# Bias-row transfers moved within the start of an eight-core transformer block, and the step orders of its first third rewritten

## What was changed

- The loads of the context (`cin`) and of the bias rows move from SyncE's queue to ScalarE's, ahead of everything else there; a small load (`touch`) that ScalarE issued goes away, with the wait for it at the end.
- `store_rows` writes 4 copies of the 8 rows and not 16, so that each copy is read by 32 partitions and not 8. It moves to behind the loads of `k 0` and `k 1`; the loads `k 2`, `k 3`, `q 0`, `v 0` and others now stand behind it. `row 0` stands behind `k 5`.
- GpSimd does `rows` first; the two halves of the first low part go to VectorE, and so does that of `k 3`; key columns come earlier.
- TensorE's fillers go from 6 and 4 to 9 and 3; `context` comes behind `l0_keys` and `l0_values`; steps between `scores 1` and `values 1` swap places. ScalarE's and VectorE's lists follow. Behind `values 2` all lists are as before.

```diff
-COPIES = 16
+COPIES = 4
 "tensor":
-        fill 6, context, l0_keys, fill 4, l0_values, l0_queries 0, l0_queries 1, k 0, l0_scores 0, l0_scores
-        1, k 1, k 2, k 3, l0_transposes 0, l0_transposes 1, k 4, l0_out 0, l0_out 1, k 5, k 6, k 7, norm_out
-        0 0, norm_out 0 1, v 0, v 1, q 0, q 1, v 2, scores 0, q 2, scores 1, q 3, v 3, k 8, scores 2,
-        transposes 0, v 4, values 0, q 4, k 9, q 5, scores 3, transposes 1, v 5, v 6, q 6, q 7, scores 4,
-        transposes 2, values 1, k 10, transposes 3, scores 5, v 7, values 2, outputs 0, outputs 1,
+        fill 9, l0_keys, l0_values, context, fill 3, l0_queries 0, l0_queries 1, k 0, l0_scores 0,
+        l0_scores 1, k 1, k 2, k 3, l0_transposes 0, l0_transposes 1, k 4, l0_out 0, l0_out 1, k 5,
+        k 6, k 7, norm_out 0 0, norm_out 0 1, v 0, v 1, q 0, q 1, v 2, scores 0, q 2, scores 1, q 3,
+        v 3, k 8, transposes 0, scores 2, v 4, q 4, k 9, scores 3, transposes 1, q 5, v 5, v 6,
+        scores 4, values 0, transposes 2, q 6, q 7, k 10, values 1, transposes 3, scores 5, v 7,
...
 "scalar":
-        context, l0_keys, split_hi first 0, l0_values, l0_queries 0, l0_queries 1, split_hi first 1, k 0,
-        split_hi k 1, l0_exps 0, k 1, l0_exps 1, split_hi k 2, k 2, l0_transposes 0, split_hi k 3,
-        l0_transposes 1, k 3, k 4, split_hi v 0, k 5, k 6, split_hi q 0, k 7, norm_hi 0 0, norm_hi 0 1,
+        l0_keys, context, split_hi first 0, l0_values, l0_queries 0, l0_queries 1, split_hi first 1,
+        k 0, split_hi k 1, l0_exps 0, k 1, l0_exps 1, split_hi k 2, k 2, split_hi k 3, l0_transposes
+        0, l0_transposes 1, k 3, k 4, split_hi v 0, k 5, k 6, split_hi q 0, k 7, split_hi q 1,
...
 "vector":
-        context, l0_keys, l0_queries 0, l0_queries 1, l0_max 0, l0_max 1, split_lo k 1, l0_norm 0, l0_norm
-        1, split_lo k 2, l0_out 0, stats 0 0, l0_out 1, stats 0 1, xn 0 0, split_lo v 0, xn 0 1, norm_out 0
+        l0_keys, context, split_lo first 0, l0_queries 0, l0_queries 1, split_lo first 1, l0_max 0,
+        l0_max 1, split_lo k 1, l0_norm 0, l0_norm 1, split_lo k 2, split_lo k 3, l0_out 0, stats 0
+        0, l0_out 1, stats 0 1, xn 0 0, xn 0 1, split_lo v 0, norm_out 0 0, norm_out 0 1, v 0,
...
 "gpsimd":
-        split_lo first 0, rows, split_lo first 1, bq, split_lo k 3, rstd 0 0, rstd 0 1, split_lo q 0,
-        split_lo v 1, key_column 0, key_column 1, key_column 2, split_lo k 5, key_column 3, key_column 4,
+        rows, key_column 0, bq, key_column 1, rstd 0 0, rstd 0 1, key_column 2, key_column 3,
+        split_lo q 0, split_lo v 1, split_lo q 1, split_lo v 2, key_column 4, key_column 5, split_lo
...
 "sync":
-        ctx, l0w, first, x, rows, load k 0, load k 1, load k 2, prm, store_rows, load k 3, load v 0, load q
-        0, load v 1, row 0, load q 1, load k 4, load k 5, row 1, load v 2, load q 2, load q 3, load v 3, row
-        2, load k 6, load o 0, load v 4, load q 4, row 3, load o 2, load o 3, load v 5, load o 1, load q 5,
+        l0w, first, x, load k 0, load k 1, store_rows, load k 2, load k 3, load q 0, prm, load v 0,
+        load q 1, load k 4, load v 1, load k 5, row 0, load v 2, load q 2, row 1, load q 3, load v
+        3, row 2, load k 6, load o 0, load v 4, load q 4, row 3, load o 2, load o 3, load v 5, load
...
             def _(act):
-                act.dma_start(touch[:, :], w_all[1, 0, :, 0:16]).then_inc(touched, 16)
+                act.dma_start(cin[:, :, :], ctx_in.rearrange("b p d -> p b d")).then_inc(in_loaded["ctx"], 16)
+                act.dma_start(bias_rows, rows_all.rearrange("s (t f) -> s t f", t=2)).then_inc(in_loaded["rows"], 16)
```

More of the change, by code:

```diff
@@ L80 @@
[L80 to L88, removed]
-    "scalar": """
-        context, l0_keys, split_hi first 0, l0_values, l0_queries 0, l0_queries 1, split_hi first 1, k 0,
-        split_hi k 1, l0_exps 0, k 1, l0_exps 1, split_hi k 2, k 2, l0_transposes 0, split_hi k 3,
-        l0_transposes 1, k 3, k 4, split_hi v 0, k 5, k 6, split_hi q 0, k 7, norm_hi 0 0, norm_hi 0 1,
[L93 to L105, removed]
@@ L106 @@
-    "vector": """
-        context, l0_keys, l0_queries 0, l0_queries 1, l0_max 0, l0_max 1, split_lo k 1, l0_norm 0, l0_norm
-        1, split_lo k 2, l0_out 0, stats 0 0, l0_out 1, stats 0 1, xn 0 0, split_lo v 0, xn 0 1, norm_out 0
[L109 to L121, removed]
@@ L122 @@
-    "gpsimd": """
-        split_lo first 0, rows, split_lo first 1, bq, split_lo k 3, rstd 0 0, rstd 0 1, split_lo q 0,
-        split_lo v 1, key_column 0, key_column 1, key_column 2, split_lo k 5, key_column 3, key_column 4,
[L125 to L129, removed]
@@ L130 @@
-    "sync": """
-        ctx, l0w, first, x, rows, load k 0, load k 1, load k 2, prm, store_rows, load k 3, load v 0, load q
-        0, load v 1, row 0, load q 1, load k 4, load k 5, row 1, load v 2, load q 2, load q 3, load v 3, row
-        2, load k 6, load o 0, load v 4, load q 4, row 3, load o 2, load o 3, load v 5, load o 1, load q 5,
-        row 4, row 5, bo, load o 6, load q 6, load k 7, row 6, load o 4, load v 6, load v 7, load q 7, row
-        7, load o 5, load o 7, load v 9, load v 8, fc1w""",
+        fill 9, l0_keys, l0_values, context, fill 3, l0_queries 0, l0_queries 1, k 0, l0_scores 0,
@@ new lines @@
+        l0_scores 1, k 1, k 2, k 3, l0_transposes 0, l0_transposes 1, k 4, l0_out 0, l0_out 1, k 5,
+        k 6, k 7, norm_out 0 0, norm_out 0 1, v 0, v 1, q 0, q 1, v 2, scores 0, q 2, scores 1, q 3,
+        v 3, k 8, transposes 0, scores 2, v 4, q 4, k 9, scores 3, transposes 1, q 5, v 5, v 6,
+        scores 4, values 0, transposes 2, q 6, q 7, k 10, values 1, transposes 3, scores 5, v 7,
+        values 2, outputs 0, outputs 1, transposes 4, scores 6, values 3, v 8, v 9, transposes 5,
+        scores 7, outputs 2, values 4, outputs 3, values 5, transposes 6, k 11, values 6, transposes
@@ new lines @@
+        7, outputs 4, values 7, outputs 5, outputs 6, v 10, outputs 7, k 12, norm_out 1 0, k 13,
+        norm_out 1 1, v 11, k 14, q 8, q 9, q 10, scores 8, k 15, q 11, scores 9, q 12, transposes
+        8, scores 10, q 13, v 12, transposes 9, scores 11, values 8, q 14, q 15, values 9,
+        transposes 10, scores 12, v 13, values 10, scores 13, transposes 11, outputs 8, values 11,
+        transposes 12, outputs 9, scores 14, v 14, outputs 10, scores 15, values 12, transposes 13,
+        outputs 11, values 13, transposes 14, v 15, outputs 12, values 14, transposes 15, outputs
@@ new lines @@
+        13, values 15, outputs 14, norm_out 2 0, outputs 15, fc1 0 0, fc1 0 1, norm_out 2 1, fc2 0 0
+        0, fc2 0 0 1, fc1 1 0, fc1 1 1, fc2 0 1 0, fc2 0 1 1, fc2 1 0 0, fc2 1 0 1, fc2 1 1 0, fc2 1
+        1 1""",
+    "scalar": """
+        l0_keys, context, split_hi first 0, l0_values, l0_queries 0, l0_queries 1, split_hi first 1,
+        k 0, split_hi k 1, l0_exps 0, k 1, l0_exps 1, split_hi k 2, k 2, split_hi k 3, l0_transposes
+        0, l0_transposes 1, k 3, k 4, split_hi v 0, k 5, k 6, split_hi q 0, k 7, split_hi q 1,
+        norm_hi 0 0, norm_hi 0 1, split_hi v 1, split_hi v 2, split_hi k 4, split_hi q 2, exps 0,
+        norm 0, exps 1, split_hi q 3, k 8, norm 1, split_hi k 5, split_hi v 3, exps 2, transposes 0,
+        k 9, split_hi o 0, exps 3, transposes 1, split_hi q 4, norm 2, split_hi o 2, split_hi k 6,
+        split_hi v 4, transposes 2, norm 3, exps 4, transposes 3, ctx_hi 0, ctx_hi 1, exps 5, norm
+        4, norm 5, split_hi o 1, transposes 4, k 10, split_hi v 5, exps 6, ctx_hi 2, split_hi q 5,
+        split_hi o 3, ctx_hi 3, exps 7, transposes 5, norm 6, ctx_hi 4, norm 7, transposes 6,
+        split_hi k 7, ctx_hi 5, transposes 7, split_hi o 4, ctx_hi 6, ctx_hi 7, k 11, k 12, norm_hi
+        1 0, k 13, norm_hi 1 1, split_hi v 6, split_hi o 6, k 14, split_hi q 6, split_hi v 7, exps
+        8, k 15, norm 8, exps 9, split_hi q 7, norm 9, transposes 8, exps 10, split_hi o 5,
+        transposes 9, exps 11, ctx_hi 8, norm 10, norm 11, transposes 10, exps 12, split_hi v 8,
+        norm 12, transposes 11, ctx_hi 9, ctx_hi 10, exps 13, transposes 12, ctx_hi 11, exps 14,
+        split_hi o 7, norm 13, norm 14, transposes 13, exps 15, ctx_hi 12, ctx_hi 13, transposes 14,
+        norm 15, transposes 15, ctx_hi 14, gelu_table, ctx_hi 15, gelu 0 0 0, gelu 0 0 1, split_hi v
+        9, gelu 0 1 0, gelu 0 1 1, gelu 1 0 0, gelu 1 0 1, gelu 1 1 0, gelu 1 1 1""",
@@ new lines @@
+    "vector": """
+        l0_keys, context, split_lo first 0, l0_queries 0, l0_queries 1, split_lo first 1, l0_max 0,
+        l0_max 1, split_lo k 1, l0_norm 0, l0_norm 1, split_lo k 2, split_lo k 3, l0_out 0, stats 0
+        0, l0_out 1, stats 0 1, xn 0 0, xn 0 1, split_lo v 0, norm_out 0 0, norm_out 0 1, v 0,
+        norm_lo 0 0, norm_lo 0 1, v 1, q 0, q 1, max 0, v 2, q 2, recip 0, max 1, q 3, v 3, split_lo
+        q 2, recip 1, max 2, v 4, q 4, max 3, q 5, v 5, recip 2, v 6, q 6, recip 3, max 4, values 0,
```

(38 more changed lines are left out.)

## The computation

```python
def _L0(x1, x2, Wq, bq, Wk, bk, Wv, bv):        # per core: 2 of 16 batches, 128 channels x 256
    q = einsum('bcn,dc->bnd', x1, Wq) + bq      # 16 features
    k = einsum('bcn,dc->bdn', x2, Wk) + bk[:, None]
    v = einsum('bcn,dc->bdn', x2, Wv) + bv[:, None]
    attn = softmax(einsum('bnd,bdm->bnm', q, k), axis=2)
    return einsum('bcm,bnm->bcn', v, attn) + x1

def _cross_attention(q_in, kv_in, ...):         # D = 256, 16 heads of 128, T = 128
    qh, kh, vh = q_in @ wq + bq, kv_in @ wk + bk, kv_in @ wv + bv
    kh = concatenate([kh, bias_k], axis=1)      # 129 keys and values
    vh = concatenate([vh, bias_v], axis=1)
    weights = softmax(einsum('bqhk,bthk->bhqt', qh, kh) / sqrt(128))
    return einsum('bhqt,bthk->bqhk', weights, vh).reshape(...) @ wo + bo

x = _L0(x, ctx, ...)
x = x + _cross_attention(layer_norm(x), ctx, layer 1)
x = x + _cross_attention(layer_norm(x), ctx, layer 2)
out = x + gelu(layer_norm(x) @ w_fc1 + b_fc1) @ w_fc2 + b_fc2      # 256 -> 1024 -> 256
```

## Where the time went without the edit

| What | Value |
|---|---|
| timed runs | 160.35 us, median of 3 (159.92 to 161.49) |
| profiled execution | span 158.7 us on the slowest core, 156.7 to 158.7 over the cores |
| TensorE busy | 153.0 us, 96% of the span |
| ScalarE busy | 115.4 us, 73% |
| VectorE busy | 102.3 us, 64% |
| GpSimd busy | 67.6 us, 43% |
| moved by DMA | 22.88 MB, mean 144 GB/s |
| mean granted TensorE clock | 1.000 on six cores, 0.988 on two |

### Profiler output for the unedited kernel

The page is one execution under the profiler, slowest core; times in us unless marked ns, Lnnn a source line. Parts: engine busy times, 40 slices in busy tenths (PEclk is TensorE's granted clock), DMA queues, the critical chain, the costliest instruction groups (busy, mean ns, idle before and its releaser), DMA issues.

```text
span 158.7 us, 3316 instructions; the slowest of 8 cores (156.7 to 158.7 us)
## 1 busy us (share of the span) xinstructions
PE 153.0 (96%) x1174; PEld 145.8 (92%) x1174; DVE 102.3 (64%) x199; ACT 115.4 (73%) x314; POOL 67.6 (43%) x54
## 2 busy tenths in 40 slices
PE   7899969999999999999999999999999999999993
PEld 6599959899999899999999999999999999999992
DVE  0128768866876476946867773469755656777991
ACT  3259776858898998999983075989989898644440
POOL 1046044699500970086991315980600066021900
PEclk9999999999999999999999999999999999999999
DMA  4895699999597158994168200019400001500001
GB/s 110 141 319 115 109 344 215 347 337 325 160 349 182 35 233 204 309 293 156 18 137 341 105 0 4 0 30 365 139 0 0 6 2 43 221 0 4 0 0 66
DMA packets 8167, 22.88 MB, mean 144 GB/s; under 512 B 976, under 2 KB 2512, under 8 KB 8024
## 3 DMA queue, kind: packets, MB, share of 16 engines
q1 hardware_dynamic: 8008, 22.67, 46.6%
q10 hardware_dynamic: 144, 0.01, 0.1%
HBM read 22.15 MB, written 0.52 MB: 143 GB/s over the span
## 4 chain that ended last, share of the span: by engine, by line
PE 84%; DMA 10%; POOL 2%; ACT 1%; SPq 1%; issue 0%; DVE 0%
PE bank L426 24%; PE bank L579 14%; PE bank L414 14%; DMA raw<-w_all 10%; PE bank L545 9%; PE bank L569 9%; PE bank L556 5%; PE bank L606 4%; PE bank L614 4%; ACT wk_hi L642 1%; PE bank L527 1%; POOL wk_lo L290 1%; POOL v L378 1%; PE bank L520 1%; ACT qT L677 0%
## 5 line engine op out<-in xcount | busy, mean ns | idle before, releaser
L290 POOL TENSOR_TENSOR wo_lo<-raw,wo_hi 128x1024 fp32r<-128x1024 f32 x6 | 14.8, 2462 | 28.5 <-ACT wo_hi L642 28.5
L696 ACT ACTIVATE prob<-bank,nmax 128x129 f32<-128x129 f32 x64 | 22.8, 377 | 4.3 <-DVE nmax L831 4.0
L290 POOL TENSOR_TENSOR wk_lo<-raw,wk_hi 128x1024 fp32r<-128x1024 f32 (+1 forms) x7 | 14.5, 2068 | 16.3 <-ACT wk_hi L642 16.3
L703 ACT ACTIVATE prob<-prob,rinv 128x128 f32<-128x128 f32 x64 | 20.2, 416 | 0.6 <-DVE rinv L838 0.6
L823 DVE SCALAR_TENSOR_TENSOR qT<-bank,bq_scaled 128x512 f32<-128x512 f32 x16 | 11.0, 690 | 11.2 <-PE bank L426 11.2
L290 POOL TENSOR_TENSOR wv_lo<-raw,wv_hi 128x1024 fp32r<-128x1024 f32 x6 | 14.8, 2471 | 7.0 <-ACT wv_hi L642 7.0
L545 PE MATMUL bank<-kT,qT 128*128 128x129 f32 x128 | 16.9, 275 | 0.0
L569 PE MATMUL bank<-pT,v 128*128 128x128 f32 x128 | 16.9, 275 | 0.0
L831 DVE TENSOR_REDUCE nmax<-bank 128x2 f32<-128x258 f32 x32 | 12.9, 422 | 6.1 <-PE bank L545 5.8
L569 PEld LDWEIGHTS bank<-pT,v 128*128 128x128 f32 x128 | 15.8, 191 | 0.2
L854 DVE TENSOR_TENSOR cTs_lo<-cT,cTs_hi 128x512 fp32r<-128x512 f32 x16 | 13.1, 819 | 4.3 <-ACT cTs_hi L717 4.1
(11 more groups left out here) (103 smaller groups left out, 382.4 us busy)
## 6 DMA issues: line engine op xcount, KB each, us to landing
raw<-w_all SPq DMA_DIRECT2D x33, 512.0 KB, 6.3
bv_less_bias_v<-bv_less_bias_v_rows SPq DMA_DIRECT2D x8, 256.0 KB, 6.9
v<-fc_in SPq DMA_DIRECT2D x1, 1024.0 KB, 4.7
raw<-w_all SPq DMA_DIRECT2D x2, 256.0 KB, 7.7
bo_rows<-bo_all SPq DMA_DIRECT2D x1, 384.0 KB, 7.4
cin<-ctx_in SPq DMA_DIRECT2D x1, 256.0 KB, 3.8
x<-x_in SPq DMA_DIRECT2D x1, 256.0 KB, 8.0
bv_less_bias_v_rows<-v SPq DMA_DIRECT2D x1, 256.0 KB
```

The lines of the kernel that those rows point to most:

```text
L290: eng.tensor_tensor(w_lo, src, w_hi.bitcast(f32), ALU.subtract).then_inc(lo_count((kind, n))[0], 1)
L696: last = act.activation(prob[:, u % 2, h, :], score_ps[half][:, j * TS:(j + 1) * TS], ACT.Exp, bias=nmax[:, u % 2, half, j:j + 1], accum_o ...
L703: last = act.activation(prob[:, u % 2, h, 0:P], prob[:, u % 2, h, 0:P], ACT.Copy, scale=rinv[:, u % 2, h:h + 1])
```

## On the chip

Run time went up by 12.3%.

The changed kernel takes 180.65 us (median of 4 runs, 180.16 to 186.0) against 160.22 us before in the same comparison: 1.1228 times as long, 95% interval 1.1175 to 1.1282. All ratios in this document compare undisturbed executions with undisturbed ones of the kernel before; in some medians a disturbed run is still counted, which moves them by up to a few us, so kernels are ranked by their ratios. The profiled execution took 180.16 us, with a span of 178.1 us on its slowest core and 162.8 us on its fastest.

What follows compares the result with a forecast made beforehand. The prediction took TensorE to bound the kernel: 160.35 us less 1.8 us (1.4 for the wait at the second `l0_out`, 0.4 for issue and `k 3`'s low part) gave 158.5 us, range 157.3 to 160.4 us.

Steps and rivals of the forecast that it cites:

- a quarter of the copies of the bias rows: Store of the bias rows: with GpSimd freed early, `k 3` lands by 16 us, removing a 1.4 us TensorE wait.
- The way to the other side: `row 0` behind `k 5` lands near 29 us, 1.8 us after the first `v` evacuation could begin: 160.4 us, up to 161.5.
- The change can pay only in the first third: TensorE has no gap worth naming from about 23 us, so only an earlier start of its unbroken stretch can gain.
- The start: First third: 1.4 us from the `l0_out` wait, 0.4 us from issue and `k 3`'s low part; until `x` lands, nothing won.
- The wait at the second `l0_out`: TensorE's largest gap there, 1.41 us for ScalarE's copy behind the high part of `k 3`; it goes, gaining 1.4 us.
- every product at the full granted clock: TensorE between 60 and 156 us: busy for all 96 us at full granted clock, its work unchanged behind `values 2`.

## Afterwards

### Why the prediction was wrong

**The main cause was taken for a saving.** The changed kernel took 180.65 us, 20.4 us more than the one before, where 158.5 us had been forecast, with a range up to 160.4 us. The prediction said that a quarter of the copies of the bias rows makes their store cheaper, and priced nothing on the side that reads them. A row is read back by a pattern whose outermost dimension is the number of copies, and with 4 there the reads ran on about 4 DMA engines of 16: two rows took 9.94 us with at most 6 packets in flight, against 2.97 us and 19 before, and the DMA share stood at 0.22 to 0.27 when little else ran. With nothing changed but the order of that pattern, 32 repeats outside and 4 copies inside, the kernel went from 180.65 to 167.87 us; that is 12.8 of the 20.4 us, and the main cause. A single packet took as long either way (87 and 84 ns in the median), so it is the number at once that differs. Setting 4 copies in the old kernel alone made it 6.3% slower. The Trainium skill, in DMA: Bandwidth & Descriptors, under Why a DMA increments its semaphore by 16 and not by 1, states that a copy uses the largest number of engines up to 16 that divides the slowest dimension of both patterns; by that rule 4 outside gives 4 engines and 32 gives 16, and this case's traces agree, with a DMA share of 0.22 and of 0.93 where a row ran all but alone, and 4.0 and 10.7 packets in flight in the mean of two rows.

**The way to the other side was seen and priced far too low.** The prediction named a late row 0, landing near 29 us, and gave it 1.8 us, from the 10.6 us that a row took before, and at the worst 161.5 us. The 1.8 us do not follow from its rows: the first evacuation of `v` began at 29.79 us before, and with the lead of 1.8 us that was forecast a row at 29 us is 1.0 us late. Row 0 did hold that evacuation, by 1.2 us. But a slow row is not only late itself: it holds the queue and its engines for the pieces behind it. Row 3 took 13.2 us to release its evacuation, TensorE waited 4.4 us for that, and ScalarE waited 7.0 us for the output weight behind it. And a small delay can cost more than itself. The 1.2 us put `hT_lo`, the low part of the normed input, on VectorE behind the start of one of GpSimd's low parts, three of which now ran one after the other from 28.12 to 35.5 us; its two operations took up to 2.56 us each, 0.42 us before, and TensorE stood 3.7 us. That the delay decides it is borne out by the single cores. In the changed kernel, with its 16-copy form and with three forms that have the spread read, 40 cores in all, the evacuation waited for row 0 not at all or up to 3.03 us; on every core where it waited 0.71 us or less the two operations took 0.8 us together, and on every core where it waited 0.76 us or more they took 2.9 to 5.1 us. With row 0 queued ahead of `k 4` no core's `hT_lo` was slow. The Trainium skill, in SBUF — State Buffer, under SBUF: two separate sides, has a VectorE operation with two SBUF inputs and a GpSimd operation that reads SBUF exclude each other for a whole instruction; the trace agrees, as 2.4 to 2.56 us is the length of one low part on GpSimd.

**"The change can pay only in the first third" was kept as if it also bounded the loss.** TensorE had no gap behind 23 us, which says what cannot be gained there; it says nothing of what the supply can lose. The rewritten lists lost about 8.7 us by themselves: with the loads on ScalarE's queue kept, the 4 copies read with the repeats outside (the spread read) and the old lists put back, the kernel took 159.47 us and not 167.87 (0.9919 and 1.0463 of the kernel before). The stream of weights runs through seven buffers, and a buffer is free only when both parts of its piece are made. ScalarE's new list makes the high part of `k 5` behind `norm 1`, so SyncE, in order, could queue `v 4` only when that buffer came free; with the spread read row 3 was queued at 47.88 us, 42.83 us in the kernel before. Making the high part of `k 5` early again, with its low part and that of `k 4` sooner on GpSimd, took the time from 1.0463 to 1.0312 of the old kernel's. With the low parts of `q 1` and `v 2` back on VectorE as well it was 1.0227; moving low parts alone gained nothing (1.0462).

What makes the other 5 us of the lists was not isolated by a run. The trace of that best form with the new lists shows a candidate, argued and not tested. The summary of the change leaves out that the low parts of `q 1`, `v 2`, `v 3` and `o 2` went from VectorE to GpSimd, and in this form GpSimd still makes those of `v 3` and `o 2`. On its slowest core:

```profile
60.09 2.39 POOL L293 TENSOR_TENSOR wk_lo<-raw,wk_hi 128x1024 fp32r<-128x1024 f32 x1
...
64.63 0.69 SPq L315 DMA_DIRECT2D bo_rows<-bo_all  x1
...
75.97 1.53 POOL L393 TENSOR_TENSOR x<-x,bo_rows 128x256 f32<-128x256 f32 x2 [4.54 <-DMA bo_rows<-bo_all]
...
79.80 2.85 POOL L293 TENSOR_TENSOR wo_lo<-raw,wo_hi 128x1024 fp32r<-128x1024 f32 x1
...
87.19 1.06 ACT L641 ACTIVATE wo_hi<-raw 128x1024 fp32r<-128x1024 f32 x1 [3.77 <-DMA raw<-w_all]
...
88.91 0.71 PE L577 MATMUL bank<-wo_hi,cTs_hi 128*128 128x256 f32 x4 [2.40 <-ACT cTs_hi L716]
```

The low part of `k 6` comes at 60.09 us, 56.21 us in the kernel before; SyncE, which needs its buffer for the load of `o 1`, queues the output bias at 64.63 us (60.73 before); GpSimd waits 4.54 us for it, so the low part that frees the buffer of the next output weight ends 4.6 us later than before, and ScalarE waits 3.77 us for that weight, and TensorE 2.4 us for ScalarE. The changed steps of TensorE between `scores 1` and `values 1` were not put back by themselves either. The other long wait there was 1.7 us for `hT_lo`.

**The start was forecast right in kind and too small.** The prediction gave it 1.8 us. The wait at the second `l0_out` went, the store was out at 6.18 us for 12.80, the weights ran at 324 GB/s for 112 between 16 and 20 us, and `norm_out` began 3.0 us earlier. How much of the 3.0 us would have stayed in the end is not shown for the new lists; with the old ones 0.8% of the time was gained (ratio 0.9919, 0.9888 to 0.9950), some 1.3 us. That comes near the 1.8 us of the forecast in part by luck: with the old lists the store was issued at 11.50 us, and the forecast gain rested on its going out early.

**The idle time also cost clock.** The prediction counted every product at the full granted clock, 2.4 GHz. After TensorE was busy for only 1.25 us between 28 and 32 us, its granted clock was 0.50, the 1.2 GHz level, from 32 to 36 us, and a group of four products of 128x256 took 1.05 us where it took 0.62 us at full clock. How many us this added in all was not worked out. The windows of the changed kernel (length, then busy us of TensorE, its weight loads, VectorE, ScalarE and GpSimd, granted clock, DMA share, GB/s):

```profile
28.00:32.00 4.00, 1.25 (x9) 1.00 (x8) 4.00 (x3) 2.05 (x3) 3.88 (x2) 0.89 0.61 185
32.00:36.00 4.00, 2.69 (x12) 2.69 (x13) 2.55 (x3) 0.00 (x0) 3.66 (x3) 0.50 0.47 130
36.00:40.00 4.00, 4.00 (x23) 3.63 (x22) 1.26 (x3) 1.18 (x2) 0.00 (x0) 0.76 0.47 168
```

### What to carry to other kernels

When a transfer's pattern is changed, look at both of its ends, and at the outermost dimension of each: a smaller factor there can cost more engines than it saves bytes, and the DMA share while such a transfer runs alone (0.22 to 0.27 here, 0.93 with the read spread) tells it. An in-order queue with few buffers passes one late step on to everything behind it; before a step list is rewritten, follow for each buffer which engine frees it last. A stretch in which the bound engine has no gap limits what a change can gain, never what it can lose.

### What the runs showed of the hardware

- Two broadcast reads of 128 x 2 KB, queued together, with 4 outside had 4.0 packets in flight in the mean; with 32 or 16 outside it was 10.7 and 10.3. One packet took 87, 84 and 84 ns in the median, so it is the number at once and not the packet that differs. All but alone, such a read started 48 packets in 1 us with 4 outside and 95 with 32.
- Weight pieces queued around a row read with 4 outside also ended at a DMA share of 0.27, as in the window from 32 to 33 us of the old kernel with 4 copies, in which no packet of a row started.
- The store of 16 copies from 8 partitions took 5.38 us in the kernel before, beside weight loads, its packets 299 ns in the median and at most 8 in flight. In the changed kernel with 16 copies, where it ran earlier, it took 4.04 us with packets of 84 ns and at most 9 in flight; so the 299 ns are not the store's alone. That of 4 copies took 1.71 us.
- Two VectorE operations of 0.42 us each, with both inputs in SBUF (the on-chip memory), stretched to as much as 2.56 us each on the slowest core beside back-to-back GpSimd operations, 4.95 us for the two.
- The cores of one execution of the changed kernel, which do the same work, had spans of 162.8 to 178.1 us, against 156.7 to 158.7 us before. The fastest is the one core on which the evacuation waited only 0.57 us for row 0 and `hT_lo` was not slowed; why its row came sooner is open.
